# GpSimd's memsets and selector copies in pieces, VectorE's row scalings with a second tensor source

**Profiler page.** One profiled execution on the slowest core, in us unless ns is written; L12 is line 12 of the kernel. 1 busy time (PEld: TensorE's weight loads), 2 busy tenths in 40 slices (PEclk: granted clock), 3 DMA queues, 4 the chain that ended last, 5 costly groups with the idle time before them and its releaser, 6 DMA issues. The chain is left out here.

```text
span 1112.8 us, 16787 instructions; the slowest of 8 cores (1095.2 to 1112.8 us)
## 1 busy us (share of the span) xinstructions
PE 888.2 (80%) x5841; PEld 745.3 (67%) x5841; DVE 654.8 (59%) x1832; ACT 545.3 (49%) x986; POOL 444.4 (40%) x585
## 2 busy tenths in 40 slices
PE   1479987988988888667888897995588886788996
PEld 1368886978777888656555554554467785667996
DVE  4777746566767653677888774124776425666342
ACT  2454654556565654324365756652464533454442
POOL 4766643645546522534212000026743124754121
PEclk9768877899999999968689998996798977777787
DMA  7220001000020012001000014000111200100000
GB/s 157 64 54 8 8 8 54 8 8 8 12 63 14 3 39 61 5 1 48 1 1 1 2 33 86 1 1 1 30 47 39 52 11 12 48 20 4 5 11 20
DMA packets 46980, 29.18 MB, mean 26 GB/s; under 512 B 29854, under 2 KB 42288, under 8 KB 46896
## 3 DMA queue, kind: packets, MB, share of 16 engines
q1 hardware_dynamic: 46896, 28.10, 9.9%
HBM read 25.73 MB, written 0.66 MB: 24 GB/s over the span
## 5 line engine op out<-in xcount | busy, mean ns | idle before, releaser
L1295 POOL TENSOR_TENSOR ffn_actT_lo<-ffn_act,ffn_actT_hi 128x256 fp32r<-128x256 f32 (+1 forms) x84 | 57.8, 694 | 148.9 <-ACT ffn_actT_hi L1038 148.3
L721 PE MATMUL ffn_work_ps<-ffn_hnT_hi,ffn_w_hi 128*128 128x256 f32 (+1 forms) x336 | 101.3, 302 | 12.6 <-DVE ffn_kA L1052 5.3
L989 ACT ACTIVATE ffn_probs<-ffn_st_ps 128x512 f32<-128x512 f32 (+1 forms) x108 | 59.6, 558 | 101.6 <-PE ffn_st_ps L775 100.8
L2062 DVE CUSTOM_DVE_ANT_0 attn_s_ps<-attn_s_ps,attn_rough_mask 128x512 f32<-128x512 f32 (+3 forms) x160 | 91.3, 629 | 17.4 <-PE attn_s_ps L1717 17.3
L723 PE MATMUL ffn_work_ps<-ffn_hnT_hi,ffn_w_lo 128*128 128x256 f32 (+1 forms) x336 | 98.9, 295 | 0.0
L722 PE MATMUL ffn_work_ps<-ffn_hnT_lo,ffn_w_hi 128*128 128x256 f32 (+1 forms) x336 | 98.7, 294 | 0.0
L721 PE MATMUL ffn_work_ps<-ffn_wqkv_hi,ffn_hT_hi 128*128 128x512 f32 x160 | 77.5, 485 | 22.0 <-DVE ffn_hT_lo L1052 15.0
L1264 POOL TENSOR_TENSOR ffn_inv<-ffn_inv,minus_half 128x8 f32<-128x8 f32 x53 | 89.7, 1692 | 4.4
L1700 PE MATMUL attn_st_ps<-attn_qT,attn_kT 128*128 128x256 f32 x288 | 77.8, 354 | 12.7 <-ACT attn_qT L1942 7.3
L1190 DVE SCALAR_TENSOR_TENSOR ffn_act<-ffn_work_ps,ffn_b,ffn_act 128x256 f32<-128x256 f32 (+1 forms) x84 | 38.7, 463 | 76.7 <-PE ffn_work_ps L723 49.3
L789 PE MATMUL ffn_o_ps<-ffn_v,ffn_probs 128*128 128x65 f32 x416 | 83.3, 292 | 0.0
(11 more groups left out here) (210 smaller groups left out, 2731.0 us busy)
## 6 DMA issues: line engine op xcount, KB each, us to landing
ffn_staged<-in_L_ffn_wqkv SPq DMA_DIRECT2D x16, 384.0 KB, 5.7
ffn_staged<-in_L_ffn_w SPq DMA_DIRECT2D x16, 341.0 KB, 3.7
ffn_rot<-in_rope_local SPq DMA_DIRECT2D x27, 128.0 KB, 4.1
ffn_staged<-in_L_ffn_wo SPq DMA_DIRECT2D x8, 256.0 KB, 4.8
ffn_x_shift<-x_tile SPq DMA_DIRECT2D x26, 63.5 KB
ffn_staged<-in_L_ffn_w SPq DMA_DIRECT2D x4, 384.0 KB, 3.5
x_tile<-in_L_attn_x SPq DMA_DIRECT2D x8, 128.0 KB, 4.0
ffn_staged<-in_L_ffn_w SPq DMA_DIRECT2D x4, 256.0 KB, 4.7
```

The lines of the kernel that those rows point to most:

```text
L721: eng.matmul(out, ahi, bhi, start=(k == 0), stop=False)
L989: eng.activation(probs[:, n % 2, h:h2 + 1:h2 - h, mine], st.of(use)[:, :, mine], ACT.Exp).then_inc(st.freed(use), 1)
L1295: eng.tensor_tensor(actT_lo[0:rows, m, 0:width], act[0:rows, m % 2, 0:width], actT_hi[0:rows, m, 0:width].bitcast(F32), ALU.subtract)\
L2062: last = eng.tensor_tensor_reduce(keys, keys, mask, 1.0, MASKED, ALU.add, ALU.max, to)
```

**Starting point.**

- time, median of 3 runs: 1106.1 us (1105.71 to 1107.55)
- the profiled execution: 1114.63 us; span of its slowest core (core 2) 1112.8 us
- spans of the 8 cores: 1095.2 to 1112.8 us
- busy: PE, DVE, ACT, POOL: 888.2, 654.8, 545.3, 444.4 us
- 460 to 480 us: PE busy, granted clock: 10.31 of 20 us, 0.76
- 440 to 460 us: PE busy, granted clock: 17.48 of 20 us, 1.00
- L235, `half` of `inverse_root`, 128x32, 6 times: 7.6 us, 1271 ns each
- L1973, rows of the attention, scaled, 128x256, 8 times: 11.5 us, 1478 ns each
- L1174, rows of the feed-forward, scaled, 128x128, 52 times: 21.9 us, 483 and 356 ns each

**Task.**

```python
def reference(x, ...):
    x = x + 0.5 * _L0_ffn_ref(_layernorm(x), ...)   # 2 layers: local attention, then feed-forward
    x = x + _L0_attn_ref(_layernorm(x), ...)        # q, k rms-normed, rope, causal softmax, @ Wo
    x = x + 0.5 * _L0_ffn_ref(_layernorm(x), ...)
    return x

def _layernorm(x, axis=-1, eps=1e-05):
    m = jnp.mean(x, axis=axis, keepdims=True)
    v = jnp.var(x, axis=axis, keepdims=True)
    return (x - m) / jnp.sqrt(v + eps)
```

**Patch.** GpSimd's memset of `qB` and its copy of selectors into `kB` are issued one head at a time (8 pieces each), the memset of `v1` one tile at a time, and the memset of `qT` in 16 pieces of 512 elements. On VectorE, the scalings of rows by mean and deviation, `tensor_scalar` with one tensor source, become `scalar_tensor_tensor`, with the deviation spread along the row as a second tensor source; the multiplication by -0.5 in `inverse_root` becomes a `tensor_tensor` with a tile of constants.

```diff
-def inverse_root(eng, chain, x, result, half, square):
+def inverse_root(eng, chain, minus_half, x, result, half, square):
-    chain.step(eng.tensor_scalar(half, x, -0.5, None, ALU.mult))
+    chain.step(eng.tensor_tensor(half, x, minus_half, ALU.mult))
...
                     if stage == "XN":
-                        eng.tensor_scalar(x_tok[:, slot(n), :], x_tok[:, slot(n), :], x_mv[:, 0:1], x_rstd[:, 0:1],
-                                          ALU.subtract, ALU.mult).then_inc(x_norm_sem, 1)
+                        eng.scalar_tensor_tensor(out=x_tok[:, slot(n), :], in0=x_tok[:, slot(n), :], scalar=x_mv[:, 0:1],
+                                                 in1=x_rstd[:, 0:1].to_broadcast([P, D]), op0=ALU.subtract,
+                                                 op1=ALU.mult).then_inc(x_norm_sem, 1)
...
                         for k, src in enumerate((x_tok[:, t, 0:P], x_shift[:, t, :])):
-                            last = eng.tensor_scalar(hn[:, k * P:(k + 1) * P], src, mv[:, 0:1], rstd[:, 0:1],
-                                                     ALU.subtract, ALU.mult)
+                            last = eng.scalar_tensor_tensor(out=hn[:, k * P:(k + 1) * P], in0=src, scalar=mv[:, 0:1],
+                                                            in1=rstd[:, 0:1].to_broadcast([P, P]), op0=ALU.subtract,
+                                                            op1=ALU.mult)
...
-                        eng.memset(qB[:, :, :, :].bitcast(F32), 0.0).then_inc(set_once, 1)
-                        eng.tensor_copy(kB[:, :, :, :].rearrange("p h r k -> p h (r k)"),
-                                        c["ident"][:, HD:HD + H].rearrange("p (h a) -> p h a", a=1)
-                                        .to_broadcast([P, H, RQ * P])).then_inc(set_once, 1)
+                        for h in range(H):
+                            last = eng.memset(qB[:, h, :, :].bitcast(F32), 0.0)
+                        last.then_inc(set_once, 1)
+                        for h in range(H):
+                            last = eng.tensor_copy(kB[:, h, :, :].rearrange("p r k -> p (r k)"),
+                                                   c["ident"][:, HD + h:HD + h + 1].to_broadcast([P, RQ * P]))
+                        last.then_inc(set_once, 1)
...
                     for t in range(2):
-                        last = eng.tensor_scalar(out[:, t, :], x1[:, n % NP * 2 + t, :], mv[:, t, 0:1],
-                                                 rstd[:, t:t + 1], ALU.subtract, ALU.mult)
+                        last = eng.scalar_tensor_tensor(out=out[:, t, :], in0=x1[:, n % NP * 2 + t, :],
+                                                        scalar=mv[:, t, 0:1], in1=rstd[:, t:t + 1].to_broadcast([P, D]),
+                                                        op0=ALU.subtract, op1=ALU.mult)
...
-                        eng.memset(v1[:, :, :, HD:VW], 1.0)
-                        eng.memset(qT[:, :, :, :, :].bitcast(F32), 0.0).then_inc(set_once, 1)
+                        flat = qT[:, :, :, :, :].bitcast(F32).rearrange("p a b c d -> p (a b c d)")
+                        for t in range(v1.shape[1]):
+                            eng.memset(v1[:, t, :, HD:VW], 1.0)
+                        for at in range(0, flat.shape[1], 512):
+                            last = eng.memset(flat[:, at:at + 512], 0.0)
+                        last.then_inc(set_once, 1)
```

More of the change, by code:

```diff
@@ L2035, in vector @@
                         chain.wait()
-                        inverse_root(eng, chain, mean_sq[:, heads], inv[:, t, heads], half_sq[:, heads], root_sq[:, heads])\
+                        inverse_root(eng, chain, c["minus_half"][:, heads], mean_sq[:, heads], inv[:, t, heads],
+                                     half_sq[:, heads], root_sq[:, heads])\
                             .then_inc(inv_sem, 1)
```

**Forecast.** The prediction took the kernel, where the change acts, to be bound by order, not by an engine's speed. Its terms, 5 + 2 - 0.5 = 6.5 us, gave 1099.6 us, with a range of 1092.5 to 1105 us.

**After the run.** Run time went down by 0.67%.

The changed kernel takes 1099.44 us against 1106.81 us, medians of 7 runs each: a ratio of 0.9933 (95% interval 0.9922 to 0.9944), 7.4 us less. One of the seven runs of the changed kernel, at 1115.56 us with the cores of one die at a lower granted clock (0.84 to 0.86), is left out of the ratio. The profiled execution took 1099.26 us; its slowest core is core 7 with 1097.5 us. For comparison with the rows of before, core 2 is read here again (span 1095.1 us; before 1112.8 us, in an execution 8 us above its median).

A forecast was written before the change was run, and what follows sets the result against it.

The forecast's parts named there:

- The stall, and that most but not all of it comes back: Attention's first stages: VectorE and TensorE get some 7.5 us back, not all reaching the end, as GpSimd writes zeros until about 474.5 us.
- The size of that term, 5 us: Attention's first stages: with the rotary sum and the scaling after it following without a wait, the gain is 5 us.
- The 2 us from the start of the kernel: Start of the kernel: a scaling waits for one piece of the selector copy at most, which gives 2 us.
- The cost of the second source, 0.5 us: Two-source 128x256 scalings: about 483 ns instead of 410, 0.07 us in each of 22, mostly off the path; 0.5 us lost.
- The inverse root's product: Inverse root: the multiplication beside a GpSimd sum that reads tiles stays as long as it is.
- The way to a slower kernel: All 52 feed-forward scalings: conflicts with GpSimd cost 0.1 us each, the 5 us are lost, 1109 us; chance of slower 0.06.

**Why the prediction came out right in its sum, and where it missed.**

**The main cause.** The gain of 7.4 us (ratio 0.9933, 0.9922 to 0.9944) comes from one place: two one-source scalings of rows on VectorE at the start of the attention no longer stand behind GpSimd's 7.07 us memset of `qT`. Before, they took 8.55 us, and TensorE was idle for 9.22 us behind them; after, 0.88 and 1.56 us. With only the attention's part of the change made (its zeros and ones in pieces, its row scalings with a second source) the ratio was 0.9938 (0.9901 to 0.9974), and the median span of a core was 6.4 us shorter than before. With all but that part the ratio was 0.9994 (0.9951 to 1.0036), the median span 0.6 us longer, and the 9.22 us of idle time were still in the trace.

**The stall, and that most but not all of it comes back: right.** The prediction said that some 7.5 us come back on VectorE and TensorE, that GpSimd still has to write the zeros until about 474.5 us, and that the rotary sum behind them sets the next step. On core 2 the sum started at 474.70 us, right after the last piece, while the inputs from VectorE had been there since 470 us; before, it started at 477.86 us. On TensorE, of the 7.66 us less ahead of the first projection 3.4 us came back as a longer wait behind the second (7.23 us, 3.81 before).

**The size of that term, 5 us: too small.** The stretch from the first to the last row scaling of the attention fell by 6.0 us (70.4 to 64.4, medians of eight cores), and 0.7 us more came until the last row scaling of the stage. The prediction put VectorE's next half and GpSimd's deviations behind the rotary sum, and counted the sum and the scaling after it. These two it had right: on core 2 the sum came 3.2 us sooner and the scaling 5.1 us (475.56 us, against the row of before here).

```profile
480.66 0.62 POOL L2152 TENSOR_TENSOR attn_qk_tok<-attn_by_cos,attn_inv 128x256 f32<-128x256 f32 x1 [2.07 <-DVE attn_inv L243]
```

But VectorE's next half did not stand behind the sum. It ran while GpSimd still wrote zeros, and the next statistics were ready at 474.72 us, against 482.90 before; so GpSimd's next deviations found their inputs there. Before:

```profile
482.98 0.24 POOL L2140 TENSOR_SCALAR attn_rstd_l<-attn_mv_l 128x2 f32<-128x2 f32 x1 [0.43 <-DVE attn_mv_l L1967]
```

After:

```profile
476.99 0.23 POOL L2151 TENSOR_SCALAR attn_rstd_l<-attn_mv_l 128x2 f32<-128x2 f32 x1
```

The step comes 6.0 us sooner. The 0.43 us of waiting for VectorE in front of it are gone, and the first of the deviations ahead of it takes 0.22 us instead of 0.59. On core 0, where a one-source instruction was held by the pieces for 4.97 us, VectorE's next half was late again, and the stretch took 67.5 us.

**The 2 us from the start of the kernel: wrong.** The prediction took the 2.83 us scaling beside the copy of selectors for time on the path. On core 2 the low part behind it came 1.9 us sooner after the change (20.79 against 22.66 us), and so did the projection that waits for it; but the low parts around 106.7 us came at the same time (106.78 against 106.74 us), and the attention's first scaling at 447.5 us both times. Part of the way can be followed. Before:

```profile
23.21 0.77 PE L721 MATMUL ffn_work_ps<-ffn_wqkv_hi,ffn_hT_hi 128*128 128x512 f32 x1 [15.01 <-DVE ffn_hT_lo L1052]
...
28.97 0.49 PE L847 MATMUL ffn_work_ps<-ident,x_tile 128*128 128x128 f32 x3
```

After:

```profile
21.35 0.76 PE L721 MATMUL ffn_work_ps<-ffn_wqkv_hi,ffn_hT_hi 128*128 128x512 f32 x1 [12.56 <-DVE ffn_hT_lo L1052]
...
27.94 0.49 PE L847 MATMUL ffn_work_ps<-ident,x_tile 128*128 128x128 f32 x3
```

The projection started 1.9 us sooner and was done only 1.0 us sooner: in both executions its passes followed each other every 0.43 us until about 26.5 us and every 0.23 us from then on, so the one that started sooner ran more of them slowly. The granted clock is 1.00 in both, and does not show why. Of what was left, 0.9 us still stood at 77 us and nothing at 96 us; where that went stays open. Only three of the eight cores had the scaling held for 2.83 us; on the others it took 0.41 to 1.09 us. The kernel with all but the attention's part, which has this change at the start, agrees: no gain (0.9994). A wait in the first 30 us of a kernel of 1100 us was counted without asking what the next hundred would do with it.

**The cost of the second source, 0.5 us: right in size for one, not seen in the sum.** The prediction put 0.07 us on each 128x256 scaling and 0.5 us on the sum. Undisturbed, such a scaling takes 476 ns instead of 404. But with GpSimd's work in pieces and all scalings one-source, the stretch took 64.5 us, no less than the 64.4 us of the full change. The inverse root's product was expected to stay as long as it was, beside a GpSimd sum that reads tiles, and did: 1282 ns with two sources, 1271 ns before.

So 6.5 us were forecast and 7.4 measured, and that the sum came so near is in part luck: the start gave nothing of its 2 us, the attention gave 1 to 1.7 us more than its 5, and the 0.5 us of cost was not seen. Some 0.7 us of the 7.4 are placed in no stage; the interval, 6.2 to 8.6 us, is wide enough for that. The way to a slower kernel that was named, two-source scalings in the feed-forward that lose 0.1 us each, did not come about: on core 2, at 128x128, they take 452 and 348 ns on average, against 483 and 356 before.

**Which half of the change does it.** With GpSimd's work in pieces and every scaling as before, the stretch was 64.5 us, as with both, and the median span of a core 6.5 us shorter than in the kernel before. With the second source alone and GpSimd's work whole, the stretch was 67.3 us and the median span 4.7 us shorter: the scalings were free, but a one-source instruction of 16 elements, which the change leaves alone, met the whole memset and took 4.09 us. The pieces are enough; the second source by itself moves the wait and wins about half of the stretch's gain. By the times alone these two runs are not settled (0.9969, 0.9935 to 1.0003, and 0.9987, 0.9946 to 1.0028). Nor do the pieces always work: on two of the 24 cores with the zeros in pieces a one-source instruction was held for 4.97 us all the same, and the stretch took 66.9 and 67.5 us there.

The Trainium skill's page SBUF — State Buffer, section Who interferes with whom, says that a VectorE instruction with two SBUF inputs contends with a GpSimd instruction that reads SBUF and not with one that only writes. The traces agree: with the second source alone, the same scaling took 0.48 us beside a memset and 2.96 us beside a copy. The section also says, of the VectorE instructions that do contend, that whoever issues first has the shared ports for the whole instruction and the other is blocked; the 7086 ns of a one-source scaling beside a memset of 7070 ns agree. The two cores where a one-source instruction waited 4.97 us do not: it stood there through some ten pieces of 0.52 us, not through one instruction, and the measurement decides.

**What to carry to other kernels.**

A long GpSimd memset or copy can stall a VectorE instruction that comes while it runs: here the one-source `tensor_scalar` beside either, the two-source one beside the copy alone. So look at the longest single duration of a short VectorE line (404 at the least, 7086 at the most), not at its mean. Cutting GpSimd's instruction into pieces of about half a microsecond helped all the VectorE instructions that met it, for 0.5 us on the zeros (7.07 to 7.58 us) and 0.8 us on the copy (2.84 to 3.66 us); but on two of 24 cores one of them was held through the run of pieces all the same, so look at every core. Rewriting single VectorE instructions frees only those, and the next one takes over the wait. Then ask when GpSimd itself is needed again: here the gain was 6 to 7 us out of 9.2 us of idle time, because GpSimd still ends its zeros late.

**What the runs showed of the hardware that was not expected.**

Pieces that follow each other without a gap in the trace mostly let VectorE in. With 16 pieces of 0.52 us each and all scalings one-source, a one-source instruction in their midst took 0.37 to 0.53 us over the eight cores, 0.16 to 0.17 us undisturbed. But the same instruction took 4.97 us, to the end of the last piece, on one core of eight with the full change (0.29 or 0.30 us on the others), and on one core of eight with the attention's part of it alone. What decides between the two is not shown.

An instruction's size is no guide to its wait: 16 elements per partition took 4.09 us beside the whole memset and 0.16 us without it. With the full change, on core 2, the wait can be seen to go by the kind of instruction, in three that follow each other while the pieces run:

```profile
469.74 0.30 DVE L2040 TENSOR_SCALAR attn_mean_sq<-attn_ss 128x16 f32<-128x16 f32 x1
...
470.07 0.17 DVE L235 TENSOR_TENSOR attn_half_sq<-attn_mean_sq,minus_half 128x16 f32<-128x16 f32 x1
470.17 0.37 DVE L236 TENSOR_SCALAR attn_inv<-attn_mean_sq 128x16 int32<-128x16 int32 x1
```

The one with two sources takes 0.17 us, the two with one source beside it 0.30 and 0.37 us.
